# Two graph layers of a four-layer network: a Chebyshev layer written out with unread matrix products, and a three-head attention layer whose softmax and copies come at another place

## The chip, the cores and the metric

The kernel runs on one core of a Trainium2 chip. The metric is the device time of one launch in microseconds (us). A core has a matrix engine (TensorE, PE in the profile; its weight loads are PEld), a vector engine (VectorE, DVE), a scalar engine (ScalarE, ACT), a general engine (GpSimd, POOL) and SyncE (SP), which issues transfers. Each runs its own instructions in program order and they meet at semaphores.

## The reference

There are 50,000 nodes with 64 features, and 50,000 edges sorted by destination. Four layers follow one another, each added to its input and normalised over the 64 features:

```python
def _cheb_conv(x, edge_index, w_norm, W0, W1, b):          # layer 0, called twice
    tx1 = segment_sum(w_norm[:, None] * x[src], dst)
    return x @ W0 + tx1 @ W1 + b
# layer 0: h = relu(cheb(x)); cheb(h);  x = layernorm(x + ...)
# layer 1: filter network on 112 edge features; layer 2: one-head attention
def _transformer_conv(x, src, dst, edge_attr, ...):         # layer 3, three times on the same x
    q = x @ Wq.T + bq;  k = x @ Wk.T + bk;  v = x @ Wv.T + bv
    e = edge_attr @ We.T
    logits = sum(q[dst] * (k[src] + e)) / sqrt(64)
    alpha = softmax of logits over the edges of one dst
    out = segment_sum((v[src] + e) * alpha, dst) + x @ Wskip.T + bskip
# s = layernorm(s + out_i) * gamma_i + beta_i for i = 0, 1, 2;  x = layernorm(x + relu(s))
```

## The kernel before

**Tiles.** The nodes are cut into 500 tiles of `S` = 100. The edges of one tile fit in `K` = 128 rows, so segment sums are products with a one-hot matrix of 128 x 100. `U` = 5 tiles make a window of the Chebyshev layer, of which there are `WB` = 100. The layers are separate stages with a barrier between; all are float32.

**The Chebyshev layer** (`window_cheb`, L1183 to L1340) is called twice. In one window POOL issues five indirect transfers that gather 128 source rows each (L1111); DVE makes five weighted one-hots (L1306); PE turns five tiles of the nodes' own rows (L1247), multiplies gathered rows by one-hots (L1257), and multiplies both by the weights (L1266, L1270); ACT copies the two turned results out of the accumulators (L1283, L1289); DVE combines them (L1314, L1315). The first call then makes two outputs; the second adds the skipped input, takes statistics (L1142, L1146), and normalises (L1156, L1158), all on DVE but the root. `stagger` (L76) writes the loop on PE, DVE, ACT and SP as a hardware loop over two windows. The gathered rows have two buffers, so POOL waits before window b until PE has used window b-2.

**The three-head layer** (`transformer`, L1921 to L2450) is written out, with one step per pair of tiles (250 pairs) and a tail. Its order is set by hand: each engine goes through `for st in range(STEPS)`, and ten steps (`GP`) are a group of 20 tiles. I call the position of a step in its group n = 0 to 9. In each step PE spreads the destination's rows (`spread`, L2097, accumulator pD), makes the weighted sums of the pair `LB` = 15 steps back (`sums`, L2131 and L2132, pO), and multiplies gathered rows by the folded weights (`products`, L2107, pY, two buffers). Every second step it turns gathered rows (L2087, pR) and own rows (`turn_x`, L2119, pX). ACT copies these out: xd (L2187), o (L2206), value (L2193), rowsT (L2181), xT (L2199). DVE multiplies and reduces logits (`dots`, L2336 and L2339), and makes weighted values (`weigh`, L2364).

Once a group comes the softmax. PE turns the group's logits (`turn_logits`, L2142), which waits for the dots of the group's last pair; DVE takes maxima (L2344 to L2346), ACT the exponential (L2210), DVE the weights (L2350 to L2355); PE turns them back (`turn_alpha`, L2150), and ACT copies them (L2216). Logits, weights and own rows share the one accumulator pX, so each waits until the others were read.

Beside it runs the chain of normalisations of an earlier group, in pieces at steps set by the table `PIECES`: squares (L2230), scalings of 20 tiles one by one in three portions of 7, 7 and 6 (`scale`, L2239 and L2241) on ACT; sums of squares (L2371), gamma (L2379), polish (L2386 to L2401), additions (L2407), the mean (L2413, L2415) and its subtraction (L2420) on DVE. The result is stored from `cen` (L2254), which has two buffers by group.

`keep_busy` (L1343) multiplies constant bf16 tiles of 128 x 128 by 128 x 512 into an accumulator, and nobody reads the result. The filter layer calls it for nine products in a window and the three-head layer for three in a step; the Chebyshev and the one-head layer do not call it.

Of the kernel before, what the change touches and what calls it, by code (L numbers as in the profile page):

```python
# [1181 lines left out]

def window_cheb(k, xs, table, w0, w1, bias, outs, skip=None):  # L1183


    nc, a, sb, sem, ps = k.nc, k.a, k.sb, k.sem, k.ps
    with k.stage() as ctx:
        g = Gather(k, ctx, table)
        norm = Norm(k, ctx)
        hot = sb(ctx, "hot", [K, 2, U, S])  # L1190
        xin = sb(ctx, "xin", [S, 2, U, D])
        left = sb(ctx, "left", [S, 2, U, D])
# [4 lines left out]
        z = sb(ctx, "z", [S, 2, U, D])  # L1197
        y = [sb(ctx, "y", [S, 2, U, D]) for o in outs]
        pX = [ps(ctx, "pX", [D, SU]) for _ in range(2)]
        pA = [ps(ctx, "pA", [D, SU]) for _ in range(2)]  # L1200
        pB = ps(ctx, "pB", [S, U * D])
        pC = ps(ctx, "pC", [S, U * D])
        names = ("s_w", "s_v", "s_xT", "s_xTs", "s_aTs", "s_hot", "s_B", "s_Bused", "s_y", "s_one", "s_v2", "s_leftused")
        s_w, s_v, s_xT, s_xTs, s_aTs, s_hot, s_B, s_Bused, s_y, s_one, s_v2, s_leftused = (sem(ctx, n) for n in names)
        s_in = [sem(ctx, "s_in") for _ in range(2)]
        s_left = [sem(ctx, "s_left") for _ in range(2)]
        s_out = [sem(ctx, "s_out") for _ in range(2)]
        with nc.Block() as block:

            @block.sync  # L1210
            def _(sp):
                sp.dma_start(wx[0:D, :], w0).then_inc(s_w, 16)
                sp.dma_start(wx[D:D + 1, :], bias.unsqueeze(0)).then_inc(s_w, 16)
                sp.dma_start(wa[:, :], w1).then_inc(s_w, 16)

                def load(b, h, r):
                    if started(r):
                        sp.wait_ge(s_leftused, b - 1)
                    sp.dma_start(left[:, h, :, :], nodes(skip, b)).then_inc(s_left[h], 16)

                def store(b, h, r):
                    sp.wait_ge(s_y, b + 1)
                    for t, o in zip(y, outs):
                        sp.dma_start(nodes(o, b), t[:, h, :, :]).then_inc(s_out[h], 16)
                if skip is None:
                    stagger(sp, WB, (0, store))
                else:
                    stagger(sp, WB, (2, load), (0, store))
                for h in range(2):
                    sp.wait_ge(s_out[h], 16 * len(outs) * WB // 2)  # L1230

            @block.gpsimd
            def _(pool):
                g.pool(pool)

            @block.tensor
            def _(pe):
                pe.wait_ge(s_w, 48)
                pe.wait_ge(s_one, 1)

                def turn_x(b, h, r):
                    pe.wait_ge(s_in[h], r * 16 + 16)
                    if started(r):
                        pe.wait_ge(s_xTs, b - 1)
                    pe.sem_inc(k.s_pe, 1)
                    for u in range(U):
                        ins = pe.transpose(pX[h][:, u * S:(u + 1) * S], xin[:, h, u, :], k.ident[0:S, 0:S])  # L1247
                    ins.then_inc(s_xT, 1)

                def gathered(b, h, r):  # L1250
                    pe.wait_ge(s_hot, b + 1)
                    if started(r):
                        pe.wait_ge(s_aTs, b - 1)
                    g.landed(pe, h, r)
                    pe.sem_inc(k.s_pe, 1)
                    for u in range(U):
                        ins = pe.matmul(pA[h][:, u * S:(u + 1) * S], g.rows[:, h, u, :], hot[:, h, u, :], start=True, stop=True)  # L1257
                    ins.then_inc(g.s_used, 1)

                def products(b, h, r):  # L1260
                    pe.wait_ge(s_xTs, b + 1)
                    if begun(b):
                        pe.wait_ge(s_Bused, b)
                    pe.sem_inc(k.s_pe, 1)
# [1584 lines left out]
```

## Time and profile before

| quantity | value |
|---|---|
| time, median of 3 runs | 4942.83 us (4939.18 to 4973.67) |
| time of the profiled execution | 4960.03 us |
| its span, first to last instruction | 4957.6 us |
| first Chebyshev call | about 421 to 1062 us |
| second Chebyshev call | about 1067 to 1773 us |
| filter layer | about 1777 to 2480 us |
| one-head layer | about 2500 to 3240 us |
| three-head layer | about 3250 to 4958 us |
| PE, DVE, ACT, POOL busy | 82%, 68%, 39%, 52% of the span |
| mean granted TensorE clock | 0.694 of full |

A time stands at a row's start and its duration behind it; an idle time in brackets is that of the engine just before the row, with what ended it. The granted clock of TensorE has two levels here, 0.50 (1.2 GHz) and 1.00 (2.4 GHz), and a figure between is a mean over a stretch with both.

### The profile page before, as it was taken

To read this page: it belongs to the slowest core of one execution; us is meant where nothing else is said; L and a number is where in the kernel's file an instruction comes from. 1 tells how busy PE (TensorE), PEld (TensorE's weight loads), DVE (VectorE), ACT (ScalarE), POOL (GpSimd) and SP (SyncE) were. 2 spreads that over 40 slices of the span, in tenths; PEclk is the share of its full clock that TensorE was granted. 3 is DMA by queue.
4 is the path that set the end of the run, shared out by engine and by line. 5 is a ranking of instruction groups with operands and counts; after the bars stand their busy time and mean duration, and the time that the engine had idled before them with its cause. 6 is when DMAs were issued, how large, how long until landed. Compare 5 with 4: busy or idle time off the path is not lost. (4 is left out here: it accounts for less than half of the span.)

```text
span 4957.6 us, 76068 instructions
## 1 busy us (share of the span) xinstructions
PE 4088.2 (82%) x20837; PEld 3297.1 (67%) x21013; DVE 3389.1 (68%) x10242; ACT 1945.5 (39%) x5057; POOL 2597.6 (52%) x2655
## 2 busy tenths in 40 slices
PE   7946999989899979999857777749888888888883
PEld 4525988988888857777656677636666666666662
DVE  7863454457777746777667777725777777777775
ACT  0001111111111126777613333324666666666665
POOL 0006777766666647777577777634333334333320
PEclk9975555555555559999955555557778778778785
DMA  4032433433333324445333333221111112111110
GB/s 110 0 110 61 88 86 87 88 77 79 79 79 79 80 58 108 115 113 114 89 92 93 97 97 98 69 52 38 40 44 45 45 44 45 44 45 45 44 28 17
DMA packets 776727, 349.11 MB, mean 70 GB/s; under 512 B 664395, under 2 KB 723495, under 8 KB 773955
## 3 DMA queue, kind: packets, MB, share of 16 engines
q1 hardware_dynamic: 441343, 197.74, 16.3%
q0 software_dynamic: 82112, 84.18, 7.8%
q10 hardware_dynamic: 253000, 64.01, 5.9%
q8 instruction: 115, 1.88, 0.2%
q14 instruction: 157, 1.29, 0.1%
HBM read 255.81 MB, written 89.86 MB: 70 GB/s over the span
## 5 line engine op out<-in xcount | busy, mean ns | idle before, releaser
L1111 POOL DMA_INDIRECT rows<-scaled,w_src x1000 | 949.5, 949 | 408.1 <-issue 300.7
L1697 POOL DMA_INDIRECT rows<-x,w_src x500 | 564.6, 1129 | 191.4 <-issue 151.4
L2055 POOL DMA_INDIRECT rows<-x,w_src x500 | 551.5, 1103 | 133.7 <-issue 127.9
L1435 POOL DMA_INDIRECT rows<-x,w_src x500 | 472.0, 944 | 212.8 <-issue 122.8
L1289 ACT ACTIVATE aT<-pA 64x500 f32<-64x500 f32 x200 | 116.0, 580 | 1007.7 <-PE pA L1257 1007.7
L2052 POOL COPY rows<-w_attr 128x8 f32<-128x8 f32 x125 | 34.2, 274 | 859.0 <-PE pR L2087 802.3
L2107 PE MATMUL pY<-wyv,rowsT 67*128 67x393 f32 x1000 | 452.6, 582 | 0.0
L1257 PE MATMUL pA<-hot,rows 128*64 128x100 f32 x2000 | 380.4, 376 | 79.1 <-DVE hot L1306 62.9
L1257 PEld LDWEIGHTS pA<-hot,rows 128*64 128x64 f32 x2000 | 322.5, 224 | 107.2 <-issue 96.7
L2336 DVE TENSOR_TENSOR prod<-pY,xd 128x390 f32<-128x390 f32 x250 | 140.3, 561 | 359.5 <-ACT value L2193 359.3
L1270 PE MATMUL pC<-wa,aT 64*100 64x64 f32 x2000 | 378.7, 372 | 0.0
L2239 ACT ACTIVATE cen<-cen,shift,rstd 100x64 f32<-100x64 f32 x1000 | 346.3, 431 | 60.9 <-DVE shift L2395 57.6
L1266 PE MATMUL pB<-wx,xT 65*100 65x64 f32 x2000 | 359.2, 365 | 0.0
L1270 PEld LDWEIGHTS pC<-wa,aT 64*100 64x100 f32 x2000 | 341.5, 274 | 23.0
L1266 PEld LDWEIGHTS pB<-wx,xT 65*100 65x100 f32 x2000 | 354.3, 285 | 0.5 <-issue 0.5
L1306 DVE TENSOR_SCALAR hot<-iota_s,w_rel,w_weight 128x100 f32<-128x100 f32 x1000 | 273.8, 356 | 97.7 <-DVE y L1321 49.7
L2107 PEld LDWEIGHTS pY<-wyv,rowsT 67*128 67x128 f32 x1000 | 227.9, 228 | 147.3 <-issue 63.1
L2131 PE MATMUL pO<-vw,hot 128*100 128x198 f32 x1000 | 311.0, 399 | 12.3 <-issue 5.9
L2132 PE MATMUL pO<-ws,xT 65*100 65x198 f32 x1000 | 312.6, 401 | 0.0
L1710 PE MATMUL pE<-er,hotT 100*128 100x1 f32 x1000 | 214.7, 346 | 116.7 <-DVE hotT L1818 116.6
L1710 PEld LDWEIGHTS pE<-er,hotT 100*128 100x128 f32 x1000 | 210.5, 322 | 123.0 <-DVE hotT L1818 92.0
L362 PE MATMUL deg<-oht,ohp 125*125 125x400 f32 x800 | 271.7, 503 | 16.5 <-DVE oht L339 16.5
(311 smaller groups left out, 8717.1 us busy)
## 6 DMA issues: line engine op xcount, KB each, us to landing
hotT<-rel_rows SPq DMA_DIRECT2D x100, 500.0 KB
stackT<-in_edge_T_dram SPq DMA_DIRECT2D x500, 56.0 KB
rows<-x,w_src POOLq DMA_INDIRECT x1500, 3.0
rows<-scaled,w_src POOLq DMA_INDIRECT x1000, 2.4
xin<-in_x_dram ACTq DMA_DIRECT2D x100, 125.0 KB
hidden<-y SPq DMA_DIRECT2D x100, 125.0 KB
scaled<-y SPq DMA_DIRECT2D x100, 125.0 KB
xin<-hidden ACTq DMA_DIRECT2D x100, 125.0 KB
```

The lines of the kernel that those rows point to most:

```text
L1111: pool.indirect_dma_start(self.rows[:, h, u, 0:D], None, self.table, bass.IndirectOffsetOnAxis(ap=self.k.w_src[:, t:t + 1].bitcast(U32), a ...
L1257: ins = pe.matmul(pA[h][:, u * S:(u + 1) * S], g.rows[:, h, u, :], hot[:, h, u, :], start=True, stop=True)
L1266: pe.matmul(pB[:, u * D:(u + 1) * D], xT[:, h, u * S:(u + 1) * S], wx[:, :], start=True, stop=True)
L1270: ins = pe.matmul(pC[:, u * D:(u + 1) * D], aT[:, h, u * S:(u + 1) * S], wa[:, :], start=True, stop=True)
L1435: pool.indirect_dma_start(rows[:, b % RB, u, :], None, x, bass.IndirectOffsetOnAxis(ap=k.w_src[:, t:t + 1].bitcast(U32), axis=0)).then_inc ...
L1697: pool.indirect_dma_start(rows[:, b % RB, u, :], None, x, bass.IndirectOffsetOnAxis(ap=k.w_src[:, t:t + 1].bitcast(U32), axis=0)).then_inc ...
L1710: ins = pe.matmul(pE[b % 2][:, u:u + 1], hotT[:, b % 2, u * K:(u + 1) * K], er[:, b % 2, u:u + 1], start=True, stop=True)
L2055: pool.indirect_dma_start(rows[:, q % RQ, u, 0:D], None, x, bass.IndirectOffsetOnAxis(ap=k.w_src[:, t:t + 1].bitcast(U32), axis=0)).then_i ...
L2107: ins = pe.matmul(pY[p % 2][:, i, 0:Y3 + HD], rowsT[:, t // Q % 2, t % Q, :], wyv[:, :], start=True, stop=True)
L2131: pe.matmul(pO[0:S, i * HD:(i + 1) * HD], hot[:, p // UP % 2, t % UT, :], vw[:, p % VR, i, :], start=True, stop=False)
L2132: ins = pe.matmul(pO[0:S, i * HD:(i + 1) * HD], xT[:, t // Q % 2, t % Q, :], ws[:, :], start=False, stop=True)
L2239: ins = act.activation(one, one, ACT.Identity, bias=shift[:, b, u:u + 1], scale=rstd[:, b, u:u + 1])
```

## The change

Of the Chebyshev layer everything is written out instead of looped, and four things differ: rings are deeper (gathered rows and inputs 4, one-hots 3, outputs 3); the input is loaded by SP instead of ACT; after the own rows, after the gathered product and after the weight products PE multiplies four unread tiles each; and the second call normalises on ACT, by pairs of windows (`GB` = 2), with one root and one reciprocal for a pair. `keep_busy` is the same function, moved up.

```diff
-        g = Gather(k, ctx, table)
-        norm = Norm(k, ctx)
-        hot = sb(ctx, "hot", [K, 2, U, S])
-        xin = sb(ctx, "xin", [S, 2, U, D])
+    RB, XB, GB, YB = 4, 4, 2, 3
+        rows = sb(ctx, "rows", [K, RB, U, D])
+        hot = sb(ctx, "hot", [K, 3, U, S])
+        xin = sb(ctx, "xin", [S, XB, U, D])
...
+                for b in range(WB):
+                    if b >= RB:
+                        pool.wait_ge(s_A, b - RB + 1)
...
-                stagger(pe, WB, (0, gathered), (1, turn_x), (0, products))
+                turn_x(0)
+                gathered(0)
+                for b in range(WB):
+                    if b + 1 < WB:
+                        turn_x(b + 1)
+                        keep_busy(pe, pF[:, :], busy, 4)
+                        gathered(b + 1)
+                    keep_busy(pe, pF[:, :], busy, 4)
+                    products(b)
+                    keep_busy(pe, pF[:, :], busy, 4)
...
+                def normalise(b):
+                    g, i = b // GB, b % GB
+                    act.wait_ge(s_scale, g + 1)
+                    if b >= YB:
+                        act.wait_ge(s_out[b % YB], 16 * (b // YB))
+                    for u in range(U):
+                        n = i * U + u
+                        ins = act.activation(y[0][:, b % YB, u, :], z[:, g % 2, i, u, :], ACT.Identity, bias=shift[:, g % 2, n:n + 1], scale=rstd[:, g % 2, n:n + 1])
+                    ins.then_inc(s_y, 1)
...
-                    stagger(dve, WB, (1, one_hots), (0, combine), (-1, finish))
+                for st in range(STEPS):
+                    if st + 2 < WB:
+                        one_hots(st + 2)
+                    if skip is not None and st % GB == 1 and GB < st <= WB + 1:
+                        scales((st - 1) // GB - 1)
+                    if st < WB:
+                        combine(st)
```

PE's instructions of one window in the Chebyshev layer, before (pX are turned own rows, pA the gathered product, pB and pC the weight products):

```order
L1257 MATMUL pA<-hot,rows 64x100 x5
L1247 MATMUL pX<-ident,xin 64x100 x5
L1266 MATMUL pB<-wx,xT 100x64 x5
L1270 MATMUL pC<-wa,aT 100x64 x5
L1257 MATMUL pA<-hot,rows 64x100 x5
```

and in the changed kernel (L1275 turns own rows, L1284 is the gathered product, L1186 the unread ones):

```order
L1275 MATMUL pX<-ident,xin 64x100 x5
L1186 MATMUL pF<-busy 128x512 x4
L1284 MATMUL pA<-hot,rows 64x100 x5
L1186 MATMUL pF<-busy 128x512 x4
L1292 MATMUL pB<-wx,xT 100x64 x5
L1295 MATMUL pC<-wa,aT 100x64 x5
L1186 MATMUL pF<-busy 128x512 x4
```

Twelve products of 512 columns were added to each window.

Of the three-head layer only the order changes:

```diff
-    LB = 15
+    LB = 16
-                  "polish": {0: 1, 1: 5, 2: 9, 3: 18}, ...
+                  "polish": {0: 1, 1: 5, 2: 9, 3: 17}, ...
     # turn_x, on PE
-                    if st >= GP:
-                        pe.wait_ge(s_shift, min(st // GP, NG))
-                    if st >= GP + 2:
-                        pe.wait_ge(s_alpha, min((st - 2) // GP, NG))
+                    if st > GP:
+                        pe.wait_ge(s_shift, min((st - 1) // GP, NG))
+                    if st >= GP + 4:
+                        pe.wait_ge(s_alpha, min((st - 4) // GP, NG))
     # PE's loop
-                    if n == 0 and 1 <= g <= NG:
-                        turn_logits(g - 1)
                     if st % 2 == 0 and st // 2 + 1 < QUADS:
                         turn_rows(st // 2 + 1)
+                    if n_x(st) is not None:
+                        turn_x(n_x(st), st)
                     if st < PAIRS:
                         spread(st)
-                    if n == 2 and 1 <= g <= NG:
+                    if n == 3 and 1 <= g <= NG:
                         turn_alpha(g - 1)
...
-                    if n_x(st) is not None:
-                        turn_x(n_x(st), st)
+                    if n == 0 and 1 <= g <= NG:
+                        turn_logits(g - 1)
     # ACT's loop
+                    if n_x(st) is not None:
+                        copy_x(n_x(st))
...
-                    for c, i in due("scale", st - 1):
-                        scale(c, i, 7, 14)
-                    if n == 0 and 1 <= g <= NG:
+                    if n == 1 and 1 <= g <= NG:
                         exps(g - 1)
                     if st < PAIRS:
                         copy_value(st)
-                    if n_x(st) is not None:
-                        copy_x(n_x(st))
+                    for c, i in due("scale", st - 1):
+                        scale(c, i, 7, 14)
     # DVE's loop: maxima and weights
-                    if n == 0 and 1 <= g <= NG:
+                    if n == 1 and 1 <= g <= NG:
```

PE at the border of two groups, before. The row with `wyv` that comes first is the products of n = 9, the last one those of n = 0:

```order
L2107 MATMUL pY<-wyv,rowsT 128x393 x2
L2119 MATMUL pX<-ident,xg 65x100 x4
L2142 MATMUL pX<-ident_8,logits 60x128
L2087 MATMUL pR<-ident_8,rows 67x128 x4
L2097 MATMUL pD<-xg,hotT 128x65 x2
L1346 MATMUL pO<-busy 128x512
L2131 MATMUL pO<-vw,hot 100x198
L2132 MATMUL pO<-ws,xT 100x198
L2131 MATMUL pO<-vw,hot 100x198
L2132 MATMUL pO<-ws,xT 100x198
L1346 MATMUL pY<-busy 128x512 x2
L2107 MATMUL pY<-wyv,rowsT 128x393 x2
```

and in the changed kernel:

```order
L2164 MATMUL pY<-wyv,rowsT 128x393 x2
L2144 MATMUL pR<-ident_8,rows 67x128 x4
L2176 MATMUL pX<-ident,xg 65x100 x4
L2154 MATMUL pD<-xg,hotT 128x65 x2
L1186 MATMUL pO<-busy 128x512
L2188 MATMUL pO<-vw,hot 100x198
L2189 MATMUL pO<-ws,xT 100x198
L2188 MATMUL pO<-vw,hot 100x198
L2189 MATMUL pO<-ws,xT 100x198
L1186 MATMUL pY<-busy 128x512 x2
L2164 MATMUL pY<-wyv,rowsT 128x393 x2
L2199 MATMUL pX<-ident_8,logits 60x128
```

The logits are now turned behind the products of n = 0 instead of ahead of them, and the own rows near the head of an even step.

ACT where the middle addition's scalings fall, before:

```order
L2193 ACTIVATE value<-pY 128x396
L2239 ACTIVATE cen<-cen,shift,rstd 100x64 x7
L2187 ACTIVATE xd<-pD 128x130
L2206 ACTIVATE o<-pO 100x396
L2239 ACTIVATE cen<-cen,shift,rstd 100x64 x7
L2193 ACTIVATE value<-pY 128x396
L2199 ACTIVATE xT<-pX 65x400
L2248 ACTIVATE rstd<-ssq 100x20
L2250 ACTIVATE rstd<-rstd 100x20
L2239 ACTIVATE cen<-cen,shift,rstd 100x64 x6
```

and in the changed kernel:

```order
L2250 ACTIVATE value<-pY 128x396
L2296 ACTIVATE cen<-cen,shift,rstd 100x64 x7
L2238 ACTIVATE rowsT<-pR 67x512
L2256 ACTIVATE xT<-pX 65x400
L2244 ACTIVATE xd<-pD 128x130
L2263 ACTIVATE o<-pO 100x396
L2250 ACTIVATE value<-pY 128x396
L2296 ACTIVATE cen<-cen,shift,rstd 100x64 x7
L2305 ACTIVATE rstd<-ssq 100x20
L2307 ACTIVATE rstd<-rstd 100x20
L2296 ACTIVATE cen<-cen,shift,rstd 100x64 x6
```

The second portion of seven scalings now stands behind the copy of value, next to the third of six.

## Rows read from the trace of the kernel before

**Rows 1.** The page: TensorE's clock in 40 slices of the span, tenths.
```profile
PEclk9975555555555559999955555557778778778785
```

**Rows 2.** Busy time by stretches: Chebyshev first and second call, filter, three-head layer.
```profile
421.20:1047.00 625.80, 609.42 (x3432) 563.03 (x3433) 309.09 (x884) 114.25 (x197) 474.60 (x497) 0.51 0.39 86
1067.00:1748.00 681.00, 611.92 (x3408) 562.33 (x3409) 532.95 (x2408) 124.88 (x291) 467.21 (x495) 0.51 0.35 79
1895.00:2395.00 500.00, 496.83 (x3352) 355.09 (x3409) 356.46 (x1426) 354.73 (x795) 373.75 (x397) 1.00 0.50 114
3506.00:4825.00 1319.00, 1106.92 (x4786) 830.50 (x4871) 991.28 (x1892) 833.67 (x2393) 482.35 (x505) 0.80 0.18 42
```

**Rows 3.** Waits: POOL, first Chebyshev call, then second call.
```profile
POOL rows L1111 <- issue: 150.3, 493, 0.3
...
POOL rows L1111 <- PE pA L1257: 90.8, 90, 1.1
```

**Rows 4.** Timeline, POOL: first and last gather of both Chebyshev calls.
```profile
421.20 0.96 POOL L1111 DMA_INDIRECT rows<-scaled,w_src  x1 [23.95 <-issue]
1049.90 0.94 POOL L1111 DMA_INDIRECT rows<-scaled,w_src  x1 [0.30 <-issue]
1067.41 0.94 POOL L1111 DMA_INDIRECT rows<-scaled,w_src  x1 [16.56 <-POOLq L164]
1753.84 0.94 POOL L1111 DMA_INDIRECT rows<-scaled,w_src  x1 [0.30 <-issue]
```

**Rows 5.** Timeline, PE: first and last of 22 turnings of logits.
```profile
3506.32 0.42 PE L2142 MATMUL pX<-ident,logits 128*60 128x128 f32 x1 [6.99 <-DVE logits L2339]
4824.59 0.42 PE L2142 MATMUL pX<-ident,logits 128*60 128x128 f32 x1 [6.67 <-DVE logits L2339]
```

**Rows 6.** Groups by line, DVE, 3506 to 4825 us: two groups with their waits.
```profile
L2336 DVE TENSOR_TENSOR prod<-pY,xd 128x390 f32<-128x390 f32 x210 | 117.8, 561 | 258.7 <-ACT value L2193 258.5 <-issue 0.2
L2379 DVE TENSOR_TENSOR cen<-o,gamma 100x1280 f32<-100x1280 f32 x21 | 31.3, 1489 | 34.2 <-DMA out_dram<-cen 34.2
```

**Rows 7.** Timeline, PE, filter layer: three unread products at half and at full clock.
```profile
1857.66 1.49 PE L1346 MATMUL pF<-busy 128*128 128x512 bf16 x3
1858.94 2.23 PE L1471 MATMUL pH<-w,soft 65*128 65x64 f32 x10
1873.98 0.81 PE L1346 MATMUL pF<-busy 128*128 128x512 bf16 x3
1874.63 1.22 PE L1463 MATMUL pE<-we,stackT 128*128 128x64 f32 x10
```

**Rows 8.** Timeline, PE, first Chebyshev call, around a spell of full clock.
```profile
662.56 1.04 PE L1257 MATMUL pA<-hot,rows 128*64 128x100 f32 x10 [0.31 <-DMA rows<-scaled,w_src]
663.53 0.62 PE L1247 MATMUL pX<-ident,xin 100*64 100x100 f32 x5
663.99 1.02 PE L1266 MATMUL pB<-wx,xT 65*100 65x64 f32 x10
664.94 1.09 PE L1270 MATMUL pC<-wa,aT 64*100 64x64 f32 x10
668.72 1.90 PE L1257 MATMUL pA<-hot,rows 128*64 128x100 f32 x10 [2.69 <-DMA rows<-scaled,w_src]
```

**Rows 9.** Timeline: the shortest first-dots wait of a group, then one whole border.
```profile
3828.19 0.56 DVE L2336 TENSOR_TENSOR prod<-pY,xd 128x390 f32<-128x390 f32 x1 [3.73 <-ACT value L2193]
...
4069.43 0.42 PE L2142 MATMUL pX<-ident,logits 128*60 128x128 f32 x1 [6.98 <-DVE logits L2339]
4078.03 0.50 ACT L2193 ACTIVATE value<-pY 128x396 f32<-128x396 f32 x1 [2.78 <-PE pY L2107]
4078.56 0.56 DVE L2336 TENSOR_TENSOR prod<-pY,xd 128x390 f32<-128x390 f32 x1 [6.33 <-ACT value L2193]
```

**Rows 10.** Timeline, ACT and DVE, the step n = 7 of that group.
```profile
4119.15 2.42 ACT L2239 ACTIVATE cen<-cen,shift,rstd 100x64 f32<-100x64 f32 x7
4121.99 0.56 DVE L2336 TENSOR_TENSOR prod<-pY,xd 128x390 f32<-128x390 f32 x1 [2.97 <-ACT value L2193]
```

More of the change, by code:

```diff
@@ L1214, in _, with load, store @@
                 sp.dma_start(wa[:, :], w1).then_inc(s_w, 16)
[L1216 to L1221, printed above, removed]
+                def load(b):
+                    if b >= XB:
+                        sp.wait_ge(s_xT, b - XB + 1)
+                    sp.dma_start(xin[:, b % XB, :, :], nodes(xs, b)).then_inc(s_in[b % XB], 16)
+                    if skip is not None:
+                        if b >= XB:
+                            sp.wait_ge(s_leftused, b - XB + 1)
+                        sp.dma_start(left[:, b % XB, :, :], nodes(skip, b)).then_inc(s_left[b % XB], 16)
+                def store(b):
                     sp.wait_ge(s_y, b + 1)
                     for t, o in zip(y, outs):
[L1224 to L1230, printed above, removed]
+                        sp.dma_start(nodes(o, b), t[:, b % YB, :, :]).then_inc(s_out[b % YB], 16)
+                for b in range(XB):
+                    load(b)
+                lag = 0 if skip is None else GB + 2
+                for b in range(WB + lag):
+                    if b + XB < WB:
+                        load(b + XB)
+                    if b >= lag:
+                        store(b - lag)
+                for h in range(YB):
+                    sp.wait_ge(s_out[h], 16 * len(outs) * len(range(h, WB, YB)))
             @block.gpsimd
             def _(pool):
-                g.pool(pool)
+                for b in range(WB):
+                    if b >= RB:
+                        pool.wait_ge(s_A, b - RB + 1)
+                    for u in range(U):
+                        t = b * U + u
+                        pool.indirect_dma_start(rows[:, b % RB, u, :], None, table,
+                                                bass.IndirectOffsetOnAxis(ap=k.w_src[:, t:t + 1].bitcast(U32), axis=0)).then_inc(s_rows[b % RB], 16)
             @block.tensor
@@ L1288, in copy_agg @@
+                def copy_agg(b):
+                    act.wait_ge(s_A, b + 1)
+                    if b >= 2:
                         act.wait_ge(s_B, b - 1)
[L1289 to L1293 removed]
+                    act.activation(aT[:, b % 2, :], pA[b % 2][:, 0:SU], ACT.Copy).then_inc(s_aTs, 1)
@@ L1295, in _ @@
+                for st in range(-1, STEPS):
+                    if 0 <= st + 1 < WB:
+                        copy_x(st + 1)
+                        copy_agg(st + 1)
+                    if skip is not None:
+                        if st % GB == 0 and GB <= st <= WB:
+                            root(st // GB - 1)
+                        if 0 <= st - GB - 1 < WB:
+                            normalise(st - GB - 1)
             @block.vector
             def _(dve):
+                dve.memset(busy[:, :], 1.0).then_inc(s_one, 1)
@@ L1343, in keep_busy @@
-def keep_busy(pe, bank, ones, n):
-    for _ in range(n):
-        pe.matmul(bank, ones[:, 512:512 + K], ones[:, 0:512], start=True, stop=True)
+                        return
+                    dve.wait_ge(s_left[b % XB], 16 * (b // XB + 1))
+                    link(dve.tensor_tensor(r, r, left[:, b % XB, :, :], ALU.add))
+                    dve.sem_inc(s_leftused, 1)
+                    for u in range(U):
+                        ins = dve.bn_stats(stats[:, b % 2, u, :], r[:, u, :])
+                    link(ins)
```

166 lines of the change are left out of this document (83 added, 83 removed).

## The prediction

> **What bounds the kernel now.** I read the clock in slices first, then the busy times of the stretches that the change touches, then the waits of each, then timelines. The reader should see that TensorE runs at the lower of its two levels through both Chebyshev calls, although it is never short of work there [rows 1, 2]: 609 of 626 us busy at a mean clock of 0.51.
>
> In the **first Chebyshev call** the bound is nevertheless POOL. It waits for nothing but its own issue, 150.3 us in 493 gathers [rows 3], and goes from 421.20 to 1049.90, so 628.7 us for 499 intervals, 1.26 us each or 6.29 us a window [rows 4]. PE needs nearly as much, 6.1 us a window by its busy time over some 99 windows [rows 2]. In the **second call** POOL waits 90.8 us in 90 windows for PE's use of the gathered rows, in a ring of two [rows 3], and the gathers go from 1067.41 to 1753.84, 686.4 us [rows 4]. DVE is 78% busy there [rows 2].
>
> The **three-head layer** has 21 groups in 1318.3 us between the turnings of logits, 62.8 us each [rows 5]. DVE is busy 991.3 us of it, 47.2 a group [rows 2]; it waits 258.7 us for the copy of value and 34.2 us for a store [rows 6], and these three with about 35 us of small gaps are all of it. So DVE sets the floor, near 48.9 us a group, and the 14 us above it are two waits. PE is busy 84% at 0.80 [rows 2].
>
> **The change part by part.**
>
> *Unread products.* Their price comes from the filter layer: three take 1.28 us at half clock and 0.65 at full, start to start [rows 7], so twelve are 5.1 or 2.6 us. The Chebyshev work itself is shown at full clock by a short spell: start to start pA 0.97, pX 0.46, pB 0.95, and pC about 1.0, together 3.4 us; then PE idles 2.69 us for gathered rows, and its next pA, at 1.90 us, is at half clock again [rows 8]. With the unread products a window takes 6.0 us at full clock, under POOL's 6.29, and 6.1 + 5.1 = 11.2 us at half. Everything hangs on which of the two holds. The filter layer, with nine such products a window, is 99% busy at 1.00 for 500 us [rows 2]; after the change PE would be 95% busy, with 43% of that in the same 512-column products. I take it that the clock holds once it is up.
>
> The Trainium skill ("TensorE: Matmul & The Clock Gate", "What's actually happening") says that the default state is throttled and activity releases it. Taken as busy time that rule speaks against the change, for PE was busy at 97% before and stayed at half; more products would then only be more work, and the kernel would be slower by the sum of the first rival. The trace disagrees with that reading, since two stages that are equally busy have different clocks.
>
> *Until the clock is up* each us at half clock loses 1 - 6.29/11.2 = 0.44 us, which POOL can't give back. The filter layer starts near 1800 us; its unread products are at half price at 1858 and at full price at 1874 [rows 7], a start of up to 70 us. The full-clock spell came with no unread products at all, so a few us can do. Of 3 and 70 us I take 30 for each call, nearer the lower since there are twelve products and not nine: 2 x 30 x 0.44 = **+26 us** (bounds 3 and 62).
>
> *Ring of four, second call.* PE at 6.0 us no longer holds POOL; its pace becomes that of the first call: 686.4 - 628.7 = **-58 us**. The first call is at that pace already: 0. Normalising moves off DVE, whose 5.3 us a window fall further, and puts five activations a window on ACT; the same form in the three-head layer takes seven in 2.42 us [rows 10], so 1.7 us a window beside 125 us in 681 now [rows 2], hidden under 6.29. At the end two windows normalise behind the last product: **+4 us**. SP gets the input's issue, one more a window; it waits there for the turned rows of three windows before the one it loads for, and a store queued behind it is a window late at most, with three output buffers: 0. Written-out code instead of loops: the filter layer is written out and runs at POOL's pace, so 0, with 10 us either way as bounds.
>
> *Logits turned behind the products of n = 0.* The chain at a border: PE has stood 6.98 us at the turning until DVE's last dots end; only then it spreads, sums and multiplies; value is copied at 4078.03, and DVE, which had maxima and little else, stands 6.33 us. The first dots of a group wait in each of the 21 groups, 3.73 to 6.33 us [rows 9], by my mean over those rows 4.6: 97 us. Now the products of n = 0 are issued ahead of that wait, and DVE has the dots of n = 0 and the chain work of two steps while PE catches up. The next products end about 8.6 us after the wait at half clock, as now from 4069.43 to 4078.03 [rows 9], and half of that at full; DVE's own work until it needs them is that of 1.7 steps of 47.2/10, about 8 us. I take 85 of 97. What is late next: turning own rows at n = 2 waits for the maxima of n = 1, so PE will stand there too, but then again with a step in hand.
>
> *Scalings behind value.* At n = 7 seven scalings hold up the copy of value and DVE stands 2.97 us [rows 10], and so it does in every group: 21 x 3.0 = 63 us, of which I take 50. The price: thirteen scalings in a row (13 x 0.35 = 4.5 us by that row) now stand ahead of the next copies of rowsT, xT and xd, for which PE's next spread waits.
>
> *The store.* A group is stored one step earlier against its next user (polish at 17 and not 18, while `LB` moves the rest by one): I take 25 of 34 us [rows 6].
>
> *The rest* of 258.7 is 98 us, from the turning of alpha behind xT and the other scalings; I take 20. *Given back* for the scalings in a row and for the clock, which falls after each stand of PE: 25. `LB` = 16 delays the last sums by a step: +5.
>
> Three-head layer: -85 - 50 - 25 - 20 + 25 + 5 = **-150 us**, some 7.4 us a group (bounds 0 and -290, both waits gone).
>
> **Sum.** -150 - 58 + 4 + 26 = -178 us. The profiled execution took 4960 us by itself (span 4957.6), so it would take 4782. It lies 17 us above the median of the runs shown, so the median after should be 4943 - 178 = **4765 us**.
>
> **Rivals.**
>
> 1. *The clock stays at half in the Chebyshev calls (slower).* One mechanism, at L1186: PE's window of 11.2 us becomes the bound of 200 windows. For it: the stage stays at half while 97% busy [rows 2], its own products are only 64 to 100 columns wide, and the spell ended. Against it: that spell came without any unread product, and PE idled in it. Price: 100 x (11.2 - 6.29) + 100 x (11.2 - 6.86) = 925 us; with -150 that is 4943 + 775 = 5718 us. It decides the sign from (150 + 54)/0.44 = about 460 us at half clock, of some 1300. Chance 0.07.
> 2. *The clock comes and goes there.* 6.0 against 6.29 leaves 5%, and every late gather opens a gap. With 200 us at half: 88 in place of 26, so 4827 us. Chance 0.13.
> 3. *The three-head stall only moves.* DVE is found waiting for value at other steps, since PE now stands for the maxima at n = 2 and for xd behind the scalings, each time dropping to half clock. For it: 84% busy at 0.80, so PE has little slack at half. Then the layer gives 60 instead of 150: 4855 us. Chance 0.16.
> 4. *The layer reaches DVE's floor.* 258.7 + 34.2 = 293 us, less 5, with the Chebyshev part at -28: 4943 - 316 = 4627 us. For it: ACT's busy time is 39.7 us a group [rows 2], 9 under DVE's floor. Against it: after a stand PE works at half clock and has no such room. Chance 0.09.
>
> The forecast has 0.55, with 4710 to 4820 as its own range. The range of 8 in 10 is 4670 to 4870: it holds the forecast, rivals 2 and most of 3, and leaves out 1, 4 and what goes beyond. About 1% (49 us) is what a measurement of this kernel tells from no change. Faster than 4893: forecast, 2, 4 and nearly all of 3, 0.88; within 1%: 0.05; slower: 0.07.
>
> **What would show it.** Clock 0.95 or more in both Chebyshev calls after a start of under 70 us; POOL in the second call waiting for issue alone and 629 us from first to last gather, the first call unchanged but for the start; the turnings of logits about 55 us apart; the first dots of a group waiting under 1 us, the wait at n = 7 gone, DVE's waits for value under 120 us in all, and the row of the store at a third. It is wrong if unread products cost 0.43 us each far into the calls, or if the groups stay above 60 us.

## The result, and the profile after

| quantity | before | changed |
|---|---|---|
| median | 4941.01 us (4 runs, 4923.87 to 4973.67) | 4675.05 us (4 runs, 4649.01 to 4677.03) |
| profiled execution | 4960.03 us | 4677.03 us |
| span | 4957.6 us | 4674.7 us |
| mean granted clock | 0.694 | 0.851 |

The ratio is 0.9434 (0.9385 to 0.9483): the changed kernel is faster by 5.7%. The forecast was a fall of 178 us; the medians differ by 266 and the profiled executions by 283. Two readings of the new time lie on either side of the lower end of the range, 4670 us: the median of 4675.05 is 5 us inside it, and the ratio times the 4942.83 us from which the forecast started is 4663, 7 us below it. Both are under the forecast's own range (4710 to 4820), between the forecast of 4765 and rival 4 at 4627. Some executions of a kernel are slower than its others whatever the kernel does, and the ratios leave them out: below, that is one of changed_four's (the profiled one) and two of no_unread_three_head's.

The page's slices of TensorE's clock, of the changed kernel, beside [rows 1]:

```profile
PEclk9986999999999976999985555555798988989895
```

Both Chebyshev calls and the filter layer are now near full clock; only the one-head layer, which the change does not touch, is left at half. The windows of the changed kernel, for the stretches of [rows 2] in the order three-head, first call, second call, filter:

```profile
3432.39:4543.89 1111.50, 994.72 (x4854) 738.23 (x4855) 983.65 (x1890) 829.53 (x2393) 540.99 (x501) 0.91 0.23 50
418.96:1043.53 624.57, 605.84 (x4617) 426.27 (x4617) 297.43 (x890) 115.10 (x198) 472.44 (x500) 0.99 0.42 88
1061.47:1688.02 626.55, 606.49 (x4617) 426.89 (x4617) 413.36 (x1907) 282.01 (x720) 474.40 (x499) 0.99 0.41 88
1820.00:2384.00 564.00, 564.00 (x3818) 399.22 (x3817) 399.79 (x1599) 396.66 (x887) 419.31 (x444) 0.99 0.51 113
```

PE is 97% busy in both Chebyshev calls, at twice the clock; before it was 97% in the first and 90% in the second. The added products filled the time that the clock gave. Timeline of PE, the start of both calls:

```profile
429.81 1.82 PE L1186 MATMUL pF<-busy 128*128 128x512 bf16 x4
...
433.71 1.04 PE L1186 MATMUL pF<-busy 128*128 128x512 bf16 x4
...
1072.96 1.91 PE L1186 MATMUL pF<-busy 128*128 128x512 bf16 x4
...
1076.89 1.04 PE L1186 MATMUL pF<-busy 128*128 128x512 bf16 x4
```

The second set of four in each call, 3.9 us after the first, is already at the price of full clock. Timeline of POOL, the first and last gathers (beside [rows 4]), and POOL's largest wait in the second call (beside [rows 3]):

```profile
418.96 0.96 POOL L1262 DMA_INDIRECT rows<-scaled,w_src  x1 [24.05 <-issue]
...
1043.53 0.94 POOL L1262 DMA_INDIRECT rows<-scaled,w_src  x1 [0.30 <-issue]
...
1061.47 0.95 POOL L1262 DMA_INDIRECT rows<-scaled,w_src  x1 [17.00 <-POOLq L164]
...
1688.02 0.95 POOL L1262 DMA_INDIRECT rows<-scaled,w_src  x1 [0.30 <-issue]
```

```profile
POOL rows L1262 <- issue: 151.8, 498, 0.3
```

The first call went from 628.7 to 624.6 us, the second from 686.4 to 626.6. POOL's 90 waits for PE are gone. Timeline of PE in the three-head layer, first and last of 22 turnings of logits, beside [rows 5]:

```profile
3432.39 0.27 PE L2199 MATMUL pX<-ident,logits 128*60 128x128 f32 x1 [1.50 <-ACT xT L2256]
...
4543.89 0.27 PE L2199 MATMUL pX<-ident,logits 128*60 128x128 f32 x1 [2.84 <-ACT xT L2256]
```

That is 1111.5 us for 21 groups, 52.9 each in place of 62.8. PE's stand of 7 us at this row is under 3 now, in 12 of the 22 rows, and what ends it is ACT's copy and not DVE. The groups by line, DVE, 3432 to 4544 us, beside [rows 6]:

```profile
L2393 DVE TENSOR_TENSOR prod<-pY,xd 128x390 f32<-128x390 f32 x210 | 117.5, 560 | 57.2 <-ACT value L2250 56.6 <-issue 0.3
...
L2464 DVE TENSOR_TENSOR cen<-cen,o 100x1280 f32<-100x1280 f32 x42 | 62.5, 1488 | 21.3 <-ACT cen L2296 21.3
...
L2464 DVE TENSOR_TENSOR cen<-cen,beta 100x1280 f32<-100x1280 f32 x21 | 31.3, 1492 | 19.5 <-ACT cen L2298 19.5
...
L2436 DVE TENSOR_TENSOR cen<-o,gamma 100x1280 f32<-100x1280 f32 x21 | 31.2, 1484 | 0.0
```

The waits for value fell from 258.7 to 57.2 us and the store's from 34.2 to 0; the additions wait 41 us for the scalings, where they waited 5 before. **Where the 283 us are**, by first instruction to first instruction of the stages: ahead of the first call 2; first call 4; second call 59; three-head layer 231 (207 in the 21 groups); the filter layer gave back 12 and the one-head layer about 2. Neither of these two was changed, and the filter layer's length lay between 678 and 737 us in the profiles below.

### The profile page after: what moved, and what is told of

Its sections match the earlier page's. It is cut to its first block and busy times, and to the rows that moved or that the text cites. A ratio compares the mean times of both kernels' runs of the same rounds, so it can differ in the third digit from the quotient of the medians.

```text
span 4674.7 us, 75228 instructions
## 1 busy us (share of the span) xinstructions
PE 3962.9 (85%) x23405; PEld 2914.4 (62%) x23405; DVE 3240.1 (69%) x9694; ACT 2106.6 (45%) x5507; POOL 2664.8 (57%) x2655
## 5 line engine op out<-in xcount | busy, mean ns | idle before, releaser
L1186 PE MATMUL pF<-busy 128*128 128x512 bf16 x3292 | 878.6, 386 | 0.0
L1754 POOL DMA_INDIRECT rows<-x,w_src x500 | 566.2, 1132 | 191.7 <-issue 151.5
L2112 POOL DMA_INDIRECT rows<-x,w_src x500 | 587.8, 1176 | 133.5 <-issue 124.5
L1492 POOL DMA_INDIRECT rows<-x,w_src x500 | 473.1, 946 | 223.6 <-issue 122.9
L1186 PEld LDWEIGHTS pF<-busy 128*128 128x128 bf16 x3292 | 293.1, 103 | 220.9 <-issue 7.4
L1368 DVE TENSOR_TENSOR z<-pC,w_dinv 100x320 f32<-100x320 f32 x200 | 98.3, 491 | 475.7 <-PE pC L1295 474.1
L2164 PE MATMUL pY<-wyv,rowsT 67*128 67x393 f32 x1000 | 412.5, 538 | 0.0
L1314 ACT ACTIVATE xT<-pX 64x500 f32<-64x500 f32 x200 | 116.2, 581 | 651.4 <-PE pX L1275 651.4
L2109 POOL COPY rows<-w_attr 128x8 f32<-128x8 f32 x125 | 63.0, 504 | 567.2 <-PE pR L2144 510.0
L1284 PEld LDWEIGHTS pA<-hot,rows 128*64 128x64 f32 x2000 | 177.7, 138 | 124.0 <-issue 124.0
L1284 PE MATMUL pA<-hot,rows 128*64 128x100 f32 x2000 | 211.2, 253 | 31.1 <-DMA rows<-scaled,w_src 22.2
L362 PEld LDWEIGHTS deg<-oht,ohp 125*125 125x125 f32 x800 | 149.3, 189 | 138.0 <-DVE oht L339 32.8
```

Of the source, the lines that this page charges most:

```text
L362: ins = pe.matmul(deg[:, :], ohp[:, h, u, :], oht[:, h, u, :], start=isinstance(b, int) and b == 0 and u == 0, stop=False, skip_group_chec ...
L1186: pe.matmul(bank, ones[:, 512:512 + K], ones[:, 0:512], start=True, stop=True)
L1284: ins = pe.matmul(pA[b % 2][:, u * S:(u + 1) * S], rows[:, b % RB, u, :], hot[:, b % 3, u, :], start=True, stop=True)
L1492: pool.indirect_dma_start(rows[:, b % RB, u, :], None, x, bass.IndirectOffsetOnAxis(ap=k.w_src[:, t:t + 1].bitcast(U32), axis=0)).then_inc ...
L1754: pool.indirect_dma_start(rows[:, b % RB, u, :], None, x, bass.IndirectOffsetOnAxis(ap=k.w_src[:, t:t + 1].bitcast(U32), axis=0)).then_inc ...
L2112: pool.indirect_dma_start(rows[:, q % RQ, u, 0:D], None, x, bass.IndirectOffsetOnAxis(ap=k.w_src[:, t:t + 1].bitcast(U32), axis=0)).then_i ...
```

## The experiments

The measure for the three-head layer is the time from the first to the last of its 25 turnings of logits, 24 groups, called the **logits span**: 1483.2 us before and 1251.2 after. In four profiles of kernels whose three-head layer is the changed one it was 1251 to 1267, so differences under 16 us there mean nothing. Each version has one profile, so the span and the waits of each are single readings. Ratios are to runs of the kernel before on the same chip.

### The two halves alone

```diff
 # cheb_only: the changed kernel with the former three-head layer
-def transformer(...):   # changed
+def transformer(...):   # before
 # three_head_only: the kernel before with the changed three-head layer
+def transformer(...):   # changed
```

> Changed Chebyshev layer, three-head layer as before. If the two parts add up, this run is 63 us faster than before (ratio 0.987), all of it in the second Chebyshev call (59) and the first (4), and the three-head layer keeps its 62.8 us a group. If the three-head layer's gain leans on something the Chebyshev part leaves behind, its groups get shorter here too.

> Chebyshev layer as before, changed three-head layer. If the parts add up: 220 to 231 us faster than before (ratio 0.953 to 0.956), groups of 52.9 us. The prediction's working would have it 150 us faster (0.970).

**cheb_only** took 4876.3 us, ratio 0.9863 (0.9793 to 0.9932), logits span 1481.7. **three_head_only** took 4724.27 us, ratio 0.9542 (0.9474 to 0.9609), logits span 1266.7 at a clock of 0.89. The parts add up within the intervals: 0.0137 and 0.0458 make 0.0595, against 0.0566 for both. The three-head layer's gain needs nothing of the Chebyshev layer's.

### The Chebyshev part: clock or rings

```diff
 # no_unread: window_cheb
                         turn_x(b + 1)
-                        keep_busy(pe, pF[:, :], busy, 4)
                         gathered(b + 1)
-                    keep_busy(pe, pF[:, :], busy, 4)
                     products(b)
-                    keep_busy(pe, pF[:, :], busy, 4)
 # ring_of_two: window_cheb
-    RB, XB, GB, YB = 4, 4, 2, 3
+    RB, XB, GB, YB = 2, 4, 2, 3
```

> The changed kernel without the twelve unread products a Chebyshev window; rings and order as changed. Theory A (the rings and the moved normalising bring the second call to POOL's pace, the clock is not needed): both calls stay within 5 us of the changed kernel's 625 and 627 us from first to last gather, at a granted clock near 0.5, since PE needs 6.1 us a window against 6.25. Theory B (the clock brings it): the second call goes back towards 686 us, up to 60 us slower.

> The changed kernel with two buffers of gathered rows instead of four, unread products kept. Theory A (the ring brought the second call to POOL's pace): POOL waits for pA again and the second call is 40 to 60 us longer. Theory B (the clock): at full clock PE uses a window's rows within 1 us, so POOL waits little and the call stays within 10 us of 627 us.

**no_unread** took 4730.24 us, ratio 0.9559 (0.9501 to 0.9617), and **ring_of_two** 4666.64 us, ratio 0.9408 (0.9333 to 0.9483), which is the changed kernel's. With a ring of two the gathers of the second call took 626.7 us and waited for issue alone: four buffers are not needed. Without unread products the first call took 648.4 us, 24 more than the changed kernel and 20 more than the kernel before, and the second 652, 25 more than the changed one and 34 less than before. Windows of both calls without unread products:

```profile
420.00:1050.00 630.00, 619.90 (x3314) 547.18 (x3315) 286.89 (x858) 110.77 (x191) 482.24 (x486) 0.50 0.41 84
1085.00:1745.00 660.00, 642.28 (x3435) 566.88 (x3435) 406.55 (x1904) 280.33 (x716) 499.24 (x499) 0.50 0.39 83
```

PE is 97 to 98% busy at 0.50. Its timeline over one window there:

```profile
1401.44 1.04 PE L1275 MATMUL pX<-ident,xin 100*64 100x100 f32 x5
1402.41 1.93 PE L1284 MATMUL pA<-hot,rows 128*64 128x100 f32 x10
1404.27 1.93 PE L1292 MATMUL pB<-wx,xT 65*100 65x64 f32 x10
1406.13 1.93 PE L1295 MATMUL pC<-wa,aT 64*100 64x64 f32 x10
1407.99 1.04 PE L1275 MATMUL pX<-ident,xin 100*64 100x100 f32 x5
```

and over one window of the kernel before, first call:

```profile
902.79 1.93 PE L1257 MATMUL pA<-hot,rows 128*64 128x100 f32 x10
904.65 1.04 PE L1247 MATMUL pX<-ident,xin 100*64 100x100 f32 x5
905.48 1.81 PE L1266 MATMUL pB<-wx,xT 65*100 65x64 f32 x10
907.23 1.93 PE L1270 MATMUL pC<-wa,aT 64*100 64x64 f32 x10
909.08 1.93 PE L1257 MATMUL pA<-hot,rows 128*64 128x100 f32 x10
```

At half clock PE is never idle in either of these two windows, and one round is 6.29 us before and 6.55 in the new order, by pX (0.83, now 0.97) and pB (1.75, now 1.86). So the kernel before stood at PE's half-clock pace in its first call too, which happened to be within 0.5% of POOL's own (624.6/499 x 5 = 6.26 us); the 6.1 us that I had taken from busy time was too little. POOL's rows show this although no wait row does: in the first call of the kernel before, 49 of 500 gathers lasted over 1 us in place of 0.94 and cost 5.5 us more together; in the changed kernel's first call none did. The new order without its unread products is slower there, by 99 rounds of 6.55 us. The 59 us of the second call are thus 34 for what lets PE run without waits (rings, written-out order, normalising on ACT; not told apart, though the ring of gathered rows is not needed once the clock is up) and 25 for the clock. The first expectation of no_unread, both calls within 5 us, failed; the second, up to 60 us, holds for less than half.

The Trainium skill ("TensorE: Matmul & The Clock Gate", "What's actually happening") says that the default state is throttled and that how busy PE has been releases it. These windows speak against reading that as busy time: 0.50 at 98% busy, and 0.99 at 97% with twelve 512-column products a window.

### The three-head layer: one edit alone, and all but it

```diff
 # scalings_only: the former layer, in ACT's loop
-                    for c, i in due("scale", st - 1):
-                        scale(c, i, 7, 14)
                     if st < PAIRS:
                         copy_value(st)
+                    for c, i in due("scale", st - 1):
+                        scale(c, i, 7, 14)
 # all_but_scalings: the changed layer with these two lines back ahead of the copy
 # own_rows_last: the changed layer, PE (and ACT's copy_x behind copy_value)
-                    if n_x(st) is not None:
-                        turn_x(n_x(st), st)
                     if st < PAIRS:
                         spread(st)
...
                         products(st)
+                    if n_x(st) is not None:
+                        turn_x(n_x(st), st)
                     if n == 0 and 1 <= g <= NG:
                         turn_logits(g - 1)
 # two_portions: the changed layer
-                        scale(c, i, 0, 7)      # 7, 7 and 6 tiles in three steps
+                        scale(c, i, 0, 10)     # 10 and 10 in two
```

> Changed Chebyshev layer; three-head layer as before but for one thing: the second portion of scalings stands behind the copy of value. From the first to the last of the 25 turnings of logits it is 1483 us before and 1251 us changed. Theory A (each edit takes its own wait): the waits at n = 7 go (3.0 us a group), those at a group's first dots (4.6) stay, 1483 less 40 to 70. Theory B (the place of the softmax is what counts, and the copies gain only once DVE is the bound): less than 25 us.

> The changed kernel, but the second portion of scalings is back ahead of the copy of value. Theory A: 1251 plus 40 to 70 us, with DVE standing about 3 us at n = 8 of each group. Theory B: 1251 plus less than 25.

> The changed kernel with the own rows turned at the end of the step and copied behind value, as before; the softmax's place and the scalings as changed. If the place of the own rows carries part of the gain that I had not counted (98 us of waits at other steps, of which I took 20), the 1251 us grow by 30 to 80; if the softmax's place and the scalings carry it all, by less than 15.

> The changed kernel with the 20 scalings in two portions of 10 in place of 7, 7 and 6: 10 behind the first step's copies, 10 behind the next step's copy of value. Ten and not thirteen stand in a row ahead of the next copies and of the next addition. If what DVE still waits for, 2 us a group at the additions and 1.6 at n = 8, is that row of thirteen, the 1251 us shrink by 20 to 60; if the longer first portion only moves the wait to the copies of the step after it, they stay within 10.

A group has three second portions of scalings. They fall on the steps n = 7, 1 and 5 before, and with `LB` = 16 on n = 8, 2 and 6.

DVE's waits in one group, us, by my means over DVE's rows in the timelines of 21 groups (n is the position of the step whose dots wait), with the runs of the next part:

| kernel | logits span | clock | n=0 | n=1 | n=2 | n=4 | n=7, 8 | additions | store |
|---|---|---|---|---|---|---|---|---|---|
| before | 1483.2 | 0.80 | 4.6 | 0.3 | 2.3 | 1.4 | 3.0 | 0.2 | 1.6 |
| scalings_only | 1458.4 | 0.79 | 4.6 | 0.1 | 2.4 | 1.9 | 0.7 | 1.5 | 1.4 |
| all_but_scalings | 1362.1 | 0.85 | 0.0 | 1.9 | 2.4 | 0 | 3.9 | 0 | 0 |
| own_rows_last | 1278.0 | 0.92 | 0.0 | 1.7 | 0.4 | 0 | 1.2 | 2.4 | 0 |
| changed | 1251.2 | 0.91 | 0.6 | 0.3 | 0.2 | 0 | 1.6 | 1.9 | 0 |
| before_doubled | 1450.8 | 0.92 | 5.1 | 0.2 | 1.4 | 0 | 3.0 | 0 | 3.6 |
| changed_doubled | 1244.1 | 1.00 | 0 | 0.1 | 0 | 0 | 1.6 | 2.7 | 0 |
| no_unread_three_head | 1464.0 | 0.61 | 0.5 | 2.3 | 1.9 | 0.7 | 3.3 | 3.1 | 0 |

The steps left out wait at most 0.5 us, but for n = 6 in all_but_scalings (0.8) and n = 5 and 6 in no_unread_three_head (1.0 and 1.5).

**scalings_only**: 4882.4 us, ratio 0.9873 (0.981 to 0.9935). The wait at n = 7 went as the prediction says, 2.3 us a group, but 1.3 came back at the additions and 0.5 at n = 4: 25 us are left in the span. The time of the whole shows none of it: cheb_only, the same kernel without this edit, is at 0.9863. **all_but_scalings**: 4761.31 us, ratio 0.9625 (0.956 to 0.969), 121 us. The two alone make 146 us and together 232, so **86 us come only when both are made**. Where they are, the table shows: chiefly at n = 1 and 2 (4.3 us a group with all but the scalings, 0.5 with both). How a portion of scalings at n = 8 gets there shows in one group of all_but_scalings, timelines of DVE, PE and ACT:

```profile
3883.70 0.57 DVE L2393 TENSOR_TENSOR prod<-pY,xd 128x390 f32<-128x390 f32 x1 [3.89 <-ACT value L2250]
...
3889.15 0.66 PE L2154 MATMUL pD<-xg,hotT 100*128 100x65 f32 x4 [2.00 <-DVE hotT L2377]
...
3902.72 0.50 ACT L2250 ACTIVATE value<-pY 128x396 f32<-128x396 f32 x1 [2.61 <-PE pY L2164]
...
3908.50 2.42 ACT L2296 ACTIVATE cen<-cen,shift,rstd 100x64 f32<-100x64 f32 x7
3910.82 0.48 ACT L2250 ACTIVATE value<-pY 128x396 f32<-128x396 f32 x1
```

DVE stands 3.89 us at n = 8 and is late with the one-hots (hotT) that PE's spread needs at n = 0; PE stands 2.00 us for them and then 1.6 for ACT's copy ahead of the logits; its clock is 0.67 in the step n = 1 and 0.65 in n = 2 by my means over the groups, where the changed kernel has 0.95 and 0.96; and value at n = 1 waits for PE, in 18 of 21 groups. At n = 2 the cause is mixed: value stands directly behind seven scalings in all 21 groups, but only 0.7 us after the products' end, and the rest of DVE's 2.4 is PE's. At n = 6 the 0.8 us is the scalings' own. The windows of the whole logits span, of all_but_scalings and of the changed kernel:

```profile
3285.10:4647.20 1362.10, 1214.38 (x5503) 900.07 (x5501) 1081.21 (x2079) 908.75 (x2605) 615.45 (x576) 0.85 0.22 46
```

```profile
3292.70:4543.90 1251.20, 1128.90 (x5503) 838.26 (x5501) 1078.20 (x2079) 908.97 (x2605) 611.36 (x576) 0.91 0.23 50
```

DVE has the same work to within 3 us and PE has the same instructions; PE takes 85 us less for them, since they run at 0.91 and not at 0.85. The 121 us of all_but_scalings hold the whole of the wait at a group's first dots, 4.6 us with scalings_only and 0.0 here. **own_rows_last**: 4662.32 us, ratio 0.9393 (0.9332 to 0.9455), span 1278.0, 11 us over the longest of the four profiles with the changed layer: 27 over the changed kernel's own, short of the 30 that I had named for one theory and over the 15 of the other. The place of the own rows carries little (1.3 us a group more at n = 1), and the time of the whole shows none of it. **two_portions**: 4729.93 us, ratio 0.9561 (0.9482 to 0.9639), 67 us worse in the span. It did halve the wait at the additions (from 41 us in 21 groups to 23 in 22), but ten scalings in a row made DVE wait 182.9 us for value and the clock fell to 0.85: a miss, and a version not worth having.

### The three-head layer: the clock by itself

```diff
 # before_doubled: the former layer;  changed_doubled: the changed layer
-                    keep_busy(pe, pO[:, :], busy, 1)
+                    keep_busy(pe, pO[:, :], busy, 2)
-                    keep_busy(pe, pY[p % 2][:, 0, :], busy, 2)
+                    keep_busy(pe, pY[p % 2][:, 0, :], busy, 4)
 # changed_four: the changed layer, 1 and 3
 # no_unread_three_head: the changed layer, both lines left out
```

> Changed Chebyshev layer; three-head layer as before with six unread products a step in place of three (4 ahead of the products, 2 ahead of the sums). First to last turning of logits is 1483 us before, at a clock of 0.80. Theory A (the clock carries the waits: a stand of PE drops it, and PE then starves DVE): the clock rises to 0.9 or more and the waits for value shrink, 1483 less 50 to 150. Theory B (the order sets the waits, the clock only follows): the stand of PE at the turning stays as long, so the clock falls there all the same and the added 0.65 us a step is work: 1483 plus 0 to 60.

> The changed kernel with six unread products a step. PE's work grows from 4.1 to 4.75 us a step at full clock, beside 5.2 measured. Theory A: the clock goes to 0.95 or more and the 1251 us shrink by 10 to 40. Theory B: too little room is left after each stand, they grow by 20 to 60.

> The changed kernel with four unread products a step (3 and 1). Between three and six: if more products buy clock, 5 to 25 us under 1251; if they only cost, 5 to 25 over.

> The changed kernel without the three unread products a step in the three-head layer; the Chebyshev layer keeps its own. If the gain beyond my forecast came through the clock (0.80 before, 0.91 after in the groups), then without the products the clock falls to 0.6 or lower, PE needs some 7 us a step in place of 4.1 to 5, and the 1251 us grow by 150 or more. If the clock only follows and DVE is the bound, they grow by less than 40.

**before_doubled**: 4840.1 us, ratio 0.9767 (0.9699 to 0.9834), of which the Chebyshev part is 0.0137; the logits span fell by 32 us, between what the two theories had named. The clock is as high as in the changed kernel, and yet the largest waits of the old order stay. Timeline of DVE, three rows of one group:

```profile
3970.72 0.56 DVE L2393 TENSOR_TENSOR prod<-pY,xd 128x390 f32<-128x390 f32 x1 [5.99 <-ACT value L2250]
...
3998.43 1.49 DVE L2436 TENSOR_TENSOR cen<-o,gamma 100x1280 f32<-100x1280 f32 x1 [3.31 <-DMA out_dram<-cen]
...
4009.73 0.56 DVE L2393 TENSOR_TENSOR prod<-pY,xd 128x390 f32<-128x390 f32 x1 [2.97 <-ACT value L2250]
```

What the clock took away at n = 2 to 5, about 2.9 us a group, came back mostly at the store, 1.9. **changed_doubled**: 4636.07 us, ratio 0.9361 (0.928 to 0.9442), span 1244.1 at full clock; **changed_four**: 4664.02 us, ratio 0.9372 (0.929 to 0.9453), span 1251.9 at 0.95. Both intervals overlap the changed kernel's: the remaining 0.09 of clock shows as 7 us in the span, less than profiles of one layer differ. changed_doubled has the lowest median of all versions, by less than these runs can tell. **no_unread_three_head**: four runs from 4814 to 5050 us, too far apart for a ratio; in its profile the logits span is 1464.0, so 213 of the 232 us are gone. Windows of the logits span, of it and then of changed_doubled:

```profile
3274.90:4738.90 1464.00, 1411.58 (x4789) 1084.04 (x4787) 1086.17 (x2079) 921.38 (x2605) 609.45 (x577) 0.61 0.19 43
```

```profile
3270.20:4514.30 1244.10, 1165.82 (x6097) 838.65 (x6213) 1078.02 (x2079) 904.41 (x2605) 609.42 (x578) 1.00 0.23 50
```

With 714 PE instructions fewer PE is busy 96% of the time: it has taken DVE's place as the engine that sets the layer's pace. What a stand does to the clock shows in a timeline of PE in the changed kernel, three times the same work:

```profile
3843.13 0.50 PE L2188 MATMUL pO<-vw,hot 128*100 128x198 f32 x2
3843.47 0.50 PE L2189 MATMUL pO<-ws,xT 65*100 65x198 f32 x2
...
3847.54 0.63 PE L2154 MATMUL pD<-xg,hotT 100*128 100x65 f32 x4 [1.82 <-ACT xd L2244]
3848.01 0.48 PE L1186 MATMUL pO<-busy 128*128 128x512 bf16 x1
3848.29 0.87 PE L2188 MATMUL pO<-vw,hot 128*100 128x198 f32 x2
3848.95 0.87 PE L2189 MATMUL pO<-ws,xT 65*100 65x198 f32 x2
...
3854.43 0.50 PE L2188 MATMUL pO<-vw,hot 128*100 128x198 f32 x2
3854.76 0.50 PE L2189 MATMUL pO<-ws,xT 65*100 65x198 f32 x2
```

PE pays 0.34 us from start to start, stands 1.82 us, then pays 0.66 for the same rows, and 0.33 again a few us later. The granted clock is 1.00 from 3840 to 3847 us, 0.57 from 3847.6 to 3851.6 and 1.00 behind it.

## Why the prediction was right in kind and short in size

**The clock in the Chebyshev calls**: right. "I take it that the clock holds once it is up" holds at 0.99, and no_unread shows that it is the unread products that lift it. Rivals 1 and 2 did not come. Of rival 3 a part came: PE still stands for xd behind the scalings (1.8 us a group at n = 9), and the additions now wait 41 us; but the layer gave 231 us and not 60.

**The start, +26 us**: mis-sized. Full price was reached within 4 us of the first unread product in both calls, and gathers that lasted over 1 us cost 0 us in the first and 1.9 in the second: measured 0 to 2. I had reckoned with up to 70 us from the filter layer, and that start did not carry over: in the changed kernel the filter layer has its first unread product at 1735 us, is granted 0.50 until 1820, 0.63 from there to 1830 and 1.00 behind that. Why the one stage takes 4 us and the other 90 is open.

**The second call, -58 us**: measured -59.9. The size is right, and the cause only in part: I put it on the ring of four, and ring_of_two shows no need for it. **The tail, +4**: 0.5. **The first call, 0**: -4, since PE's half-clock pace of 6.29 us was just above POOL's; "waits for nothing but its own issue" was true of the wait rows and missed the gathers that PE held up.

**Logits behind the products of n = 0, -85**: 4.6 us a group became 0.6, 21 x 4.0 = 85. Right. **The scalings, -50**: 3.0 at n = 7 became 1.55 at n = 8, 21 x 1.4 = 30; and alone they give 25 over 24 groups, since the scalings in a row then make the additions wait. **The store, -25**: -34. **`LB`, +5**: with the whole head and tail it is -24, of which -22 stands ahead of the first turning in [rows 5]; three groups there went from 164.9 to 139.7 us.

**The step that failed** is "*The rest* of 258.7 is 98 us [...] I take 20". The waits at n = 1 to 6 fell by 87 us: 44 of them at n = 2 (2.3 us a group, now 0.2), 42 at n = 3 to 5 (2.1, now 0.05), nothing at n = 1. I had put the 98 us on the turning of alpha and on the other scalings, and had no working for the 20.

- At n = 3 and 4 neither is the direct cause. PE stands 1.6 us a group at n = 2 for ACT's copy ahead of the turning of alpha, and by my means it is granted 0.70 in the step n = 3 and 0.84 in n = 4; in the changed kernel both are 1.00. These waits are after-effects of a stand, and either cure takes them alone: they are gone with the clock up and the order as it was (before_doubled), and with the order changed and the scalings not (all_but_scalings, where both steps are at 1.00).
- At n = 2 value waits for PE in all 21 groups before. More clock alone takes 0.8 of the 2.3 us (before_doubled). With the order changed but for the scalings 2.4 us stand there all the same, from other causes: the chain shown above, from the scalings at n = 8 through PE's clock. Only order and scalings together leave 0.2.

So a stand at one step is paid for again at later ones, and an edit that removes it takes those too; my sum gave each edit its own row only. **"Given back", +25**, was right for the scalings (41 us at the additions, 5 before) and wrong for the clock, whose sign was the other way: it rose from 0.80 to 0.91 and gave. Measured by the same items, the 21 groups are -85 - 30 - 34 - 87 + 41, and -12 for DVE's own work (8 us less) and small gaps: -207.

In these terms the miss of 105 us is 67 at the rest, 26 at the start and 22 at the head of the layer; all other differences sum to 10 the other way, with 14 for the two untouched layers in it. Rival 4 comes nearest: DVE is 88% busy in the groups, and 52.9 us is 4.0 above the floor of 48.9 that I named. What I held against it, that PE works at half clock after a stand, is true of this kernel too (the timeline above); but once most stands were gone there was little left for it to cost.

**Open.** The wait at n = 0 and the store are gone with all_but_scalings; which of the softmax's later place, `LB` and polish at 17 does what within its 121 us was not tried. Nor were fewer than twelve unread products in a Chebyshev window. How the 34 us of the second call divide between written-out order, rings and normalising on ACT is open as well.

## What to carry to other kernels

Where an engine's stands lower its clock, the rows of its waits do not add up: here the scalings' edit was worth 25 us with the other stands in place and 111 without them, though the row that it aimed at was 3 to 4 us a group in both. A busy share near 100% at half clock is a bound although no row shows a wait for it; take the price of a round from start to start over one whole round, not from busy time divided by a count. Before you reorder a stage for an engine at half clock, look whether it has long constant products at all: here twelve a window took 24 and 25 us off the two calls.

## What the runs showed of the hardware

- A stage can be 98% busy on PE for 600 us and be granted 0.50 throughout (no_unread), while the same stage, 97% busy with twelve bf16 products of 512 columns added to a window, is at full price 4 us after the first of them and at 0.99 over the call (the changed kernel). The filter layer, with nine a window, took some 90 us to get there in the same run.
- The same float32 products cost differently at half clock in the two orders: the turnings of own rows 0.83 us behind the gathered product and 0.97 ahead of it, the weight products pB 1.75 and 1.86 (before and no_unread). The former is also written as a loop, so that it is the order alone is not shown.
- When PE holds up POOL's buffers, POOL need not show a wait: in no_unread one gather of a window lasts some 1.23 us and not 0.94, in 80 and 92 of 100 windows. The gathers over 1 us cost 25.0 and 27.4 us more in the two calls, which is about the 24 and 25 by which these are longer than the changed kernel's. Timeline of POOL without unread products:

```profile
1401.54 0.94 POOL L1262 DMA_INDIRECT rows<-scaled,w_src  x1 [0.30 <-issue]
1402.79 1.23 POOL L1262 DMA_INDIRECT rows<-scaled,w_src  x1 [0.30 <-issue]
1404.32 0.95 POOL L1262 DMA_INDIRECT rows<-scaled,w_src  x1 [0.30 <-issue]
```
